# Slot tiles of a mixture of experts: w1 as the stationary operand, hidden units on partitions

## The chip, the cores and the metric

The kernel runs on one core of a Trainium2 chip. The metric is the device time of one execution in microseconds (us); it is given as the median of several runs. TensorE (PE) multiplies, VectorE (DVE) and ScalarE (ACT) work element by element, GpSimd (POOL) here issues the indirect DMAs of the slot stage, SyncE (SP) issues the other DMAs. Each engine runs its own queue in order and waits on semaphores that the others count up.

## The reference

Two layers of a perceiver block work on x, 64 x 32 tokens of 256 channels: cross attention, attention, an fp8 linear layer, cross attention with a mask, a gated mixer, and at the end a mixture of experts. Only the last one is touched:

```
router_probs = softmax(flat @ router_w + router_b)
topk_probs, topk_idx = top_k(router_probs, 2)
shared_out = gelu(flat @ sw1 + sb1) @ sw2 + sb2
h1 = gelu(einsum('td,edh->teh', flat, rw1) + rb1[None])
expert_out = einsum('teh,ehd->ted', h1, rw2) + rb2[None]
mixed = einsum('ted,te->td', expert_out, weights)
out = shared_out + mixed
```

There are 2048 tokens, 8 experts, 256 channels and 512 hidden units; all of it is float32. Each token's output needs its two best experts only.

## The kernel before

The layers run one after the other. In the last one a token is sorted to its two experts: the router's results give each pair of token and expert a place in a list, in which each expert's part is filled up to whole tiles of 128 rows. These are the slots: SLOTS = 39 tiles of 128 rows, each of one expert. The expert of a slot is known at run time only; it stands in me_owner, and expert_of(eng, i) reads it into a register of an engine (L1382: a TENSOR_LOAD and two register instructions). The weights of all experts lie in SBUF (me_w: 8 experts, w1 and w2 with 1024 elements per partition each), so a slot's weights are a part of me_w at a register's address.

For a slot i the kernel before does this:

- POOL gathers the 128 rows into one of SB = 4 row buffers (L1491), up to four slots ahead.
- PE transposes them, "turn" (2 transposes, L1395), and ACT copies the result to me_sT (L1434).
- PE multiplies: me_sT is the stationary operand, w1 streams with 512 columns, twice, as there are 256 channels (L1414, "up"). The result has the slot's rows on partitions and the hidden units along the row.
- DVE adds the expert's bias out of PSUM into me_sb (L1455); the bias table me_eb1 is the same on all partitions, 512 values an expert. ACT applies the Gelu from me_sb to me_sh (L1441).
- PE transposes the 128 x 512 hidden tile back (4 transposes, L1406), DVE copies it to me_hT (L1469).
- PE multiplies by w2 (L1422, "y": 4 matmuls of 256 columns), DVE adds the second bias into me_y (L1461, "y-add"), POOL scatters me_y to a list in HBM (L1500).

Each float32 matmul stands in the trace as two records with a weight load each. The order is written out by hand in slot_tensor, slot_scalar and slot_vector, one slot deep: PE's turn of the loop holds the transposes of slot i-1, up of slot i, y of slot i-1, and the row transposes of slot i+1. up and y alternate between two PSUM banks each, me_sT, me_sb, me_sh and me_hT between two buffers. The stage stands between the two halves of the shared expert (shared_tensor, L1313 and L1323), whose Gelu has its bias in the ACT instruction already (L1370). After the slots the sync engine loads the listed rows back and DVE mixes them into x.

Semaphores of earlier layers are used again: in the lists of the order below, ffn0_amax_ready tells that an up product is done, ffn0_q_ready that the Gelu is, mix1_out_done that a y product is, mix1_xT_ready that me_sT is filled, ffn0_scaled that the first bias is added.

Of the kernel before, what the change touches and what calls it, by code (L numbers as in the profile page):

```python
# [25 lines left out]
ALU = mybir.AluOpType  # L26
# [28 lines left out]
def build(nc, a):  # L55

    with ExitStack() as ctx:
# [1079 lines left out]
        used = {"norm_ready": "norm_ready", "xT_done": "qT_done", "xT_ready": "qT_ready", "up_done": "exponent_ready", "h_ready": "magic_ready", "down_done": "out_done", "acc_ready": "x_updated", "x_biased": "x_biased", "s_biased": "scaled", "s_h_ready": "q_ready", "s_up_done": "amax_ready", "hT_done": "added", "hT_ready": "stats_ready"}  # L1137
# [169 lines left out]
        def shared_tensor(pe, groups):  # L1307
# [20 lines left out]
            if groups[0] > 0:  # L1328
                ready(pe, "s_biased", SLOTS)
                ready(pe, "y_ready", SLOTS)  # L1330
# [53 lines left out]
        def slot_tensor(pe):  # L1384
# [15 lines left out]
            for i in range(SLOTS + 1):  # L1400
                if i > 0:
                    ready(pe, "s_h_ready", i)
                    if i > 2:
                        ready(pe, "hT_ready", i - 2)
                    for m in range(HM):
                        mm = nc.tensor.transpose(psum[:, 2 + (i - 1) % 2, m * P:(m + 1) * P], me_sh[:, (i - 1) % 2, m * P:(m + 1) * P], ident[:])  # L1406
                    mm.then_inc(me["hT_done"], 1)
                if i < SLOTS:
                    ready(pe, "sT_ready", i + 1)
                    if i >= 2:  # L1410
                        ready(pe, "s_biased", i - 1)
                    for k in range(KC):
                        w = me_w[:, bass.ds(e, 1), 0, k * HID:(k + 1) * HID].rearrange("p e c -> p (e c)")
                        mm = nc.tensor.matmul(psum[:, i % 2, :], me_sT[:, i % 2, k, :], w, start=(k == 0), stop=(k == KC - 1))  # L1414
                    mm.then_inc(me["s_up_done"], 1)
                if i > 0:
                    ready(pe, "hT_ready", i)
# [7 lines left out]
                if i + 1 < SLOTS:  # L1425
                    turn(i + 1)
                    e = expert_of(pe, i + 1)

        def slot_scalar(act):
# [5 lines left out]

            turn(0)
            for i in range(SLOTS):
                ready(act, "s_biased", i + 1)
                if i >= 2:
                    ready(act, "hT_done", i - 1)  # L1440
                nc.scalar.activation(me_sh[:, i % 2, :], me_sb[:, i % 2, :], ACT.Gelu).then_inc(me["s_h_ready"], 1)  # L1441
                if i + 1 < SLOTS:
                    turn(i + 1)

        def slot_vector(dve):
            ready(dve, "expert_ready", 1)
            dve.wait_ge(me["experts_loaded"], 16 * (E + 2))
            e = expert_of(dve, 0)
            for i in range(SLOTS + 1):
                if i < SLOTS:  # L1450
                    ready(dve, "s_up_done", i + 1)
                    if i >= 2:
                        ready(dve, "s_h_ready", i - 1)
                    b = me_eb1[:, bass.ds(e, 1), :].rearrange("p e c -> p (e c)")
                    nc.vector.tensor_tensor(me_sb[:, i % 2, :], psum[:, i % 2, :], b, ALU.add).then_inc(me["s_biased"], 1)  # L1455
                if i > 0:
                    ready(dve, "y_done", i)
                    if i > SB:
                        dve.wait_ge(y_stored[(i - 1) % SB], 16 * ((i - 1) // SB))
                    b = me_eb2[:, bass.ds(own, 1), :].rearrange("p e c -> p (e c)")  # L1460
                    nc.vector.tensor_tensor(me_y[:, (i - 1) % SB, :], psum[:, 6 + (i - 1) % 2, 0:D], b, ALU.add).then_inc(me["y_ready"], 1)  # L1461
# [440 lines left out]
```

## Time and profile before

| | us |
|---|---|
| median of 3 runs | 1125.88 |
| lowest, highest run | 1116.66, 1129.49 |
| profiled execution, its own time | 1124.76 |
| profiled execution, span | 1123.0 |

| engine | busy us | share of the span |
|---|---|---|
| PE | 977.5 | 87% |
| DVE | 695.8 | 62% |
| ACT | 422.7 | 38% |
| POOL | 313.8 | 28% |

A profile is one execution as the hardware profiler saw it. Its page gives busy times of the engines and the chain that ended last: followed back from the last instruction, at each step, to what released it or to the instruction before it on its engine. The trace behind it is asked for stretches of time (windows), for instructions in order of time (timeline), for groups by line, and for waits. PE's records are pipelined: one that lasts 379 ns can be followed by the next after 216 ns. PEclk is the TensorE clock that was granted, as a share of 2.4 GHz; it is one of two levels, 2.4 or 1.2 GHz, and the share is its mean over a stretch. The slot stage lies between 906 and 1085 us.

### The profile page before, as it was taken

The numbers are of one execution on the slowest core, as the hardware profiler recorded it, in microseconds if no ns is written. First come the engines' busy times: TensorE is split into PE (matmuls) and PEld (weight loads), VectorE is DVE, ScalarE is ACT, GpSimd is POOL, SyncE is SP. The second block draws the span as 40 slices with busy tenths as digits, with TensorE's granted clock in tenths as the row PEclk, the third lists the DMA queues.
The fourth block names the chain that finished last, engine by engine and source line by source line (L and its number), as shares of the span: only waits on it lengthen the run. The fifth ranks groups of instructions, "written<-read, shape, count | busy, mean of one in ns | idle before, by whom it ended". The sixth has DMA issues, their size and how long they took to land.

```text
span 1123.0 us, 40391 instructions
## 1 busy us (share of the span) xinstructions
PE 977.5 (87%) x16758; PEld 736.7 (66%) x16758; DVE 695.8 (62%) x1841; ACT 422.7 (38%) x1070; POOL 313.8 (28%) x328
## 2 busy tenths in 40 slices
PE   1999878998624899999999999999697889999996
PEld 0678656786412588888888888887473556666654
DVE  4688757887598366666666666666566824343435
ACT  1222213232153465655565655554343212222220
POOL 3101201110076234333333344330224034444410
PEclk9999968999756999999999999999698999999999
DMA  6002300000001011121111111200462011211124
GB/s 217 21 23 62 111 3 2 4 4 4 2 1 45 1 47 46 52 84 46 46 46 46 46 46 48 80 11 3 168 257 75 2 43 60 62 58 61 58 96 156
DMA packets 29646, 62.99 MB, mean 56 GB/s; under 512 B 5904, under 2 KB 22224, under 8 KB 26032
## 3 DMA queue, kind: packets, MB, share of 16 engines
q1 hardware_dynamic: 25744, 50.37, 12.9%
q0 software_dynamic: 3744, 10.23, 2.9%
q8 instruction: 134, 2.20, 0.8%
q14 instruction: 24, 0.20, 0.1%
HBM read 51.28 MB, written 9.31 MB: 54 GB/s over the span
## 4 chain that ended last, share of the span: by engine, by line
PE 55%; issue 5%; DVE 5%; ACT 3%; DVEq 0%; ACTq 0%; PEldq 0%
PE psum L722 13%; PE psum L1414 7%; PE psum L1422 6%; PE psum L795 6%; PE psum L784 4%; PE psum L810 3%; PE psum L1323 3%; ACT x_p L878 2%; PE psum L1313 2%; PE psum L1088 2%; PE psum L1406 2%; PE psum L643 1%; PE psum L765 1%; PE psum L820 1%; PE psum L1081 1%
## 5 line engine op out<-in xcount | busy, mean ns | idle before, releaser
L878 ACT ACTIVATE x_p<-x_s,x_nmax 128x257 f32<-128x257 f32 x256 | 127.4, 500 | 112.0 <-DVE x_nmax L911 112.0
L941 DVE COPY x_pT<-psum 128x512 f32<-128x512 f32 x128 | 88.2, 689 | 67.9 <-PE psum L795 65.5
L911 DVE CUSTOM_DVE_ANT_0 x_s<-psum,x_mask 128x257 f32<-128x257 f32 x256 | 93.6, 422 | 44.2 <-PE psum L784 43.8
L795 PE MATMUL psum<-ident,x_p 128*128 128x128 f32 x512 | 80.0, 279 | 8.0 <-ACT x_p L878 1.8
L1414 PE MATMUL psum<-me_w,me_in 128*128 x156 | 77.1, 616 | 5.1 <-ACT me_in L1434 0.6
L1422 PEld LDWEIGHTS psum<-me_w,me_out 128*128 128x128 f32 x312 | 59.2, 190 | 25.3 <-issue 19.3
L1422 PE MATMUL psum<-me_w,me_out 128*128 x312 | 73.8, 379 | 0.9 <-DVE me_out L1469 0.9
L795 PEld LDWEIGHTS psum<-ident,x_p 128*128 128x128 f32 x512 | 58.2, 141 | 19.8 <-ACT x_p L878 18.1
L968 POOL TENSOR_TENSOR x_ctx1l<-x_ctx,x_ctx1h 128x2128 fp32r<-128x2128 f32 x8 | 37.9, 4740 | 113.6 <-ACT x_ctx1h L649 113.6
L1441 ACT ACTIVATE me_sh<-me_sb 128x512 f32<-128x512 f32 x39 | 24.6, 630 | 116.7 <-DVE me_sb L1455 113.7
L968 POOL TENSOR_TENSOR x_ctx0l<-x_ctx,x_ctx0h 128x2128 fp32r<-128x2128 f32 x8 | 38.6, 4824 | 100.4 <-ACT x_ctx0h L649 100.4
L810 PEld LDWEIGHTS psum<-x_v,x_pT 128*32 128x32 f32 x4096 | 44.8, 112 | 32.8 <-DVE x_pT L941 20.1
L896 DVE TENSOR_SCALAR x_k<-psum,x_bk 128x258 f32<-128x258 f32 x128 | 57.6, 481 | 12.7 <-PE psum L722 11.7
L1500 POOL DMA_INDIRECT moe_outs<-me_out,me_goal x39 | 38.5, 987 | 96.2 <-DVE me_out L1461 96.2
L1455 DVE TENSOR_TENSOR me_sb<-psum,me_eb 128x512 f32<-128x512 f32 x39 | 27.0, 692 | 53.1 <-PE psum L1414 53.1
L995 POOL TENSOR_TENSOR x_vlbd<-x_vl,row_pick 32x256 f32<-32x256 f32 x64 | 44.8, 724 | 49.9 <-ACT x_vl L874 49.9
L810 PE MATMUL psum<-x_v,x_pT 128*32 128x16 f32 x4096 | 57.4, 186 | 0.0
L234 PE MATMUL psum<-sm_v,sm_pT 32*32 32x17 f32 x4096 | 44.4, 182 | 12.3 <-issue 10.5
L859 ACT ACTIVATE x_v<-psum 128x512 f32<-128x512 f32 x64 | 38.2, 597 | 43.0 <-PE psum L722 43.0
L234 PEld LDWEIGHTS psum<-sm_v,sm_pT 32*32 32x32 f32 x4096 | 40.0, 107 | 20.9 <-issue 17.8
L1491 POOL DMA_INDIRECT me_in<-moe_rows,me_token x39 | 37.9, 973 | 50.8 <-DVE me_token L1302 33.8
L1414 PEld LDWEIGHTS psum<-me_w,me_in 128*128 128x128 f32 x156 | 26.4, 189 | 32.6 <-issue 32.6
(274 smaller groups left out, 2506.9 us busy)
## 6 DMA issues: line engine op xcount, KB each, us to landing
x_ctx<-in_ctx SPq DMA_DIRECT2D x16, 1064.0 KB, 5.0
me_w<-in_moe_w SPq DMA_DIRECT2D x8, 1024.0 KB, 12.4
me_got<-moe_outs SPq DMA_DIRECT2D x8, 512.0 KB, 8.6
x_mask<-in_mask SPq DMA_DIRECT2D x16, 128.5 KB, 3.6
x<-in_x SPq DMA_DIRECT2D x4, 512.0 KB, 5.5
sm_cT<-in_ctx SPq DMA_DIRECT2D x16, 128.0 KB, 2.1
me_eb<-in_moe_eb SPq DMA_DIRECT2D x1, 2048.0 KB, 24.3
moe_rows<-me_xn SPq DMA_DIRECT2D x4, 512.0 KB, 2.9
```

What stands on the lines that cost most here:

```text
L234: mm = nc.tensor.matmul(psum[strip(b), O, h * DO:(h + 1) * DO], sm_pT[strip(b), u, h * S:(h + 1) * S], sm_v[strip(b), u, h, :], start=True ...
L722: mm = nc.tensor.matmul(out, v, w, start=(first and n == 0), stop=(last and n == len(pairs) - 1), **kw)
L784: mm = nc.tensor.matmul(psum[S * j:S * (j + 1), 2 + rg, 0:SK], x1_qs[rows, par, half, m, b * S:(b + 1) * S], x1_k[rows, b % 2, m, 0:SK], s ...
L795: mm = nc.tensor.transpose(psum[:, 6, (2 * r + k) * P:(2 * r + k + 1) * P], x1_p[:, column(b, CB * c + r), k * P:(k + 1) * P], ident[:])
L810: mm = nc.tensor.matmul(psum[S * j:S * (j + 1), 7, n * DH:(n + 1) * DH], x1_pT[:, c, r, k, j * S:(j + 1) * S], x1_v[:, b % 2, k, (j * G + ...
L878: nc.scalar.activation(x1_p[:, n, :], x1_s[:, rg, :], ACT.Exp, bias=x1_nmax[:, par, n:n + 1], scale=-1.0, accum_out=x1_sum[:, par, n:n + 1 ...
L896: nc.vector.tensor_scalar(x1_k[:, b % 2, m, :], kv_bank(n)[:, 0:SP], x1_bk[:, m:m + 1], None, ALU.add).then_inc(x1[f"kv{n % 2}_free"], 1)
L911: nc.vector.tensor_tensor_reduce(out=x1_s[:, rg, :], in0=psum[:, 2 + rg, 0:SK], in1=x1_mask[par][:, b, :], scale=1.0, scalar=-2 * MASKED, ...
L941: nc.vector.tensor_copy(x1_pT[:, c].rearrange("p r k s -> p (r k s)"), psum[:, 6, :]).then_inc(x1["pT_ready"], 1)
L968: nc.gpsimd.tensor_tensor(low[:], x1_ctx[:], high[:].bitcast(F32), ALU.subtract).then_inc(x1["ctx_split"], 1)
L1414: mm = nc.tensor.matmul(psum[:, i % 2, :], me_sT[:, i % 2, k, :], w, start=(k == 0), stop=(k == KC - 1))
L1422: mm = nc.tensor.matmul(psum[:, 6 + (i - 1) % 2, 0:D], me_hT[:, (i - 1) % 2, m, :], w, start=(m == 0), stop=(m == HM - 1))
```

## The change

The first product of a slot is turned round: blocks of w1 are loaded as the stationary operand, 128 channels by 128 hidden units, and the slot's rows (me_sT, 128 columns) are streamed. Its result has the hidden units on partitions, which is the form that the second product reads. So the four transposes of the hidden tile and their copy go; the bias lies along partitions and moves into ACT's Gelu, one instruction for each of the four blocks of 128 units (m), from PSUM straight into me_hT. The bias table me_eb1 shrinks to 4 values per partition and expert. ACT now reads the expert of a slot too.

The stationary blocks don't come from me_w at a register's address: DVE copies a slot's w1 (1024 elements per partition) into one of two fixed buffers first. These are me_sb and me_sh under the name me_up. A new semaphore name, up_w_ready, counts the copies; it takes the place of s_biased (ffn0_scaled). PE's loop turn is now: up of slot i, the row transposes of slot i+1, y of slot i-1.

```diff
@@ slot_tensor
             for i in range(SLOTS + 1):
+                if i < SLOTS:
+                    ready(pe, "sT_ready", i + 1)
+                    ready(pe, "up_w_ready", i + 1)
+                    if i >= 2:
+                        ready(pe, "s_h_ready", i - 1)
+                    for m in range(HM):
+                        for k in range(KC):
+                            mm = nc.tensor.matmul(psum[:, i % 2, m * P:(m + 1) * P], me_up[i % 2][:, k * HID + m * P:k * HID + (m + 1) * P],
+                                                  me_sT[:, i % 2, k, :], start=(k == 0), stop=(k == KC - 1), skip_group_check=True)
+                    mm.then_inc(me["s_up_done"], 1)
+                    if i + 1 < SLOTS:
+                        turn(i + 1)
                 if i > 0:
                     ready(pe, "s_h_ready", i)
-                    if i > 2:
-                        ready(pe, "hT_ready", i - 2)
-                    for m in range(HM):
-                        mm = nc.tensor.transpose(psum[:, 2 + (i - 1) % 2, m * P:(m + 1) * P], me_sh[:, (i - 1) % 2, m * P:(m + 1) * P], ident[:])
-                    mm.then_inc(me["hT_done"], 1)
-                if i < SLOTS:
-                    ready(pe, "sT_ready", i + 1)
-                    if i >= 2:
-                        ready(pe, "s_biased", i - 1)
-                    for k in range(KC):
-                        w = me_w[:, bass.ds(e, 1), 0, k * HID:(k + 1) * HID].rearrange("p e c -> p (e c)")
-                        mm = nc.tensor.matmul(psum[:, i % 2, :], me_sT[:, i % 2, k, :], w, start=(k == 0), stop=(k == KC - 1))
-                    mm.then_inc(me["s_up_done"], 1)
-                if i > 0:
-                    ready(pe, "hT_ready", i)
                     if i > 2:
                         ready(pe, "y_ready", i - 2)
@@ slot_scalar
             for i in range(SLOTS):
-                ready(act, "s_biased", i + 1)
-                if i >= 2:
-                    ready(act, "hT_done", i - 1)
-                nc.scalar.activation(me_sh[:, i % 2, :], me_sb[:, i % 2, :], ACT.Gelu).then_inc(me["s_h_ready"], 1)
+                e = expert_of(act, i)
                 if i + 1 < SLOTS:
                     turn(i + 1)
+                ready(act, "s_up_done", i + 1)
+                if i >= 2:
+                    ready(act, "y_done", i - 1)
+                for m in range(HM):
+                    ins = nc.scalar.activation(me_hT[:, i % 2, m, :], psum[:, i % 2, m * P:(m + 1) * P], ACT.Gelu,
+                                               bias=me_eb1[:, bass.ds(e, 1), m:m + 1].rearrange("p e m -> p (e m)"))
+                ins.then_inc(me["s_h_ready"], 1)
@@ slot_vector
+            def up_weights(i):
+                e = expert_of(dve, i)
+                if i >= 2:
+                    ready(dve, "s_up_done", i - 1)
+                nc.vector.tensor_copy(me_up[i % 2], me_w[:, bass.ds(e, 1), 0, :].rearrange("p e c -> p (e c)")).then_inc(me["up_w_ready"], 1)
+                return e
+
+            after = up_weights(0)
+            for i in range(SLOTS):
+                e = after
                 if i + 1 < SLOTS:
-                    e = expert_of(dve, i + 1)
-                if i < SLOTS:
-                    ready(dve, "hT_done", i + 1)
-                    if i >= 2:
-                        ready(dve, "y_done", i - 1)
-                    nc.vector.tensor_copy(me_hT[:, i % 2].rearrange("p m s -> p (m s)"), psum[:, 2 + i % 2, :]).then_inc(me["hT_ready"], 1)
+                    after = up_weights(i + 1)
+                ready(dve, "y_done", i + 1)
+                if i >= SB:
+                    dve.wait_ge(y_stored[i % SB], 16 * (i // SB))
+                b = me_eb2[:, bass.ds(e, 1), :].rearrange("p e c -> p (e c)")
+                nc.vector.tensor_tensor(me_y[:, i % SB, :], psum[:, 6 + i % 2, 0:D], b, ALU.add).then_inc(me["y_ready"], 1)
@@ build and layout
-            me_eb1 = scratch("me_eb1", [P, E, HID])
+            me_eb1 = scratch("me_eb1", [P, E, HM])
+            me_up = [v[:].rearrange("p i c -> p (i c)") for v in (me_sb, me_sh)]
-    out["moe1_eb1"] = wide(f["L1_ffn_rb1"]).reshape(P, E, HID)
+    out["moe1_eb1"] = np.ascontiguousarray(f["L1_ffn_rb1"].reshape(E, HM, P).transpose(2, 0, 1))
```

Where the instructions stand now is best seen in the order in which each engine gets them. PE first, in the middle of the stage, in the kernel before: the end of one y product (L1422), the row transposes (L1395), the expert's register (L1382), the four transposes of the hidden tile (L1406), the next up product (L1414).

```order
L1422 ISA
L1422 MATMUL psum<-me_w,me_out 128x256
L1395 MATMUL psum<-ident,me_in 128x128 [waits mix1_xT_ready,moe1_row_loaded3]
L1395 MATMUL psum<-ident,me_in 128x128
L1382 TENSOR_LOAD me_owner
L1382 ISA x2
L1406 MATMUL psum<-ident,me_sh 128x128 [waits ffn0_stats_ready,ffn0_q_ready]
L1406 MATMUL psum<-ident,me_sh 128x128 x3
L1414 ISA [waits ffn0_scaled,mix1_xT_ready]
L1414 MATMUL psum<-me_w,me_in 128x512
L1414 ISA
L1414 MATMUL psum<-me_w,me_in 128x512
```

Six transposes and a register load lie between a y product and the next up product (ffn0_stats_ready tells that me_hT is filled). The same place in the changed kernel: the end of the y product of slot 0 (now L1419), the expert's register, the up product of slot 2 (L1408) out of the buffer me_sb, the row transposes of slot 3, the beginning of the y product of slot 1.

```order
L1419 ISA
L1419 MATMUL psum<-me_w,me_out 128x256
L1382 TENSOR_LOAD me_owner
L1382 ISA x2
L1408 MATMUL psum<-me_in,me_sb 128x128 [waits ffn0_q_ready,ffn0_scaled,mix1_xT_ready]
L1408 MATMUL psum<-me_in,me_sb 128x128 x7
L1395 MATMUL psum<-ident,me_in 128x128 [waits mix1_xT_ready,moe1_row_loaded3]
L1395 MATMUL psum<-ident,me_in 128x128
L1419 ISA [waits ffn0_q_ready]
L1419 MATMUL psum<-me_w,me_out 128x256
```

The up product of a slot now follows the y product of the slot two before directly, the row transposes stand behind it, and it waits for ffn0_scaled, which now counts DVE's copies of w1. On DVE, the kernel before in the middle of the stage: the first bias (L1455), the second bias of the slot before (L1461), the copy of the hidden tile (L1469).

```order
L1455 ISA [waits ffn0_q_ready,ffn0_amax_ready]
L1455 TENSOR_TENSOR me_sb<-psum,me_eb 128x512
L1461 ISA [waits moe1_y_stored0,mix1_out_done]
L1461 TENSOR_TENSOR me_out<-psum,me_eb 128x256
L1382 TENSOR_LOAD me_owner
L1382 ISA x2
L1469 COPY me_out<-psum 128x512 [waits mix1_out_done,ffn0_added]
```

Each of these three waits for another group of PE (ffn0_added tells that the hidden tile is transposed). DVE in the changed kernel, from the y-add of slot 0 on (now L1467), with the copies of w1 for slots 2 and 3 (L1455) into me_sb and me_sh:

```order
L1467 ISA [waits mix1_out_done]
L1467 TENSOR_TENSOR me_out<-psum,me_eb 128x256
L1382 TENSOR_LOAD me_owner
L1382 ISA x2
L1455 ISA [waits ffn0_amax_ready]
L1455 COPY me_sb<-me_w 128x1024
L1467 ISA [waits mix1_out_done]
L1467 TENSOR_TENSOR me_out<-psum,me_eb 128x256
L1382 TENSOR_LOAD me_owner
L1382 ISA x2
L1455 ISA [waits ffn0_amax_ready]
L1455 COPY me_sh<-me_w 128x1024
```

Between two y-adds there is now one copy; the copy for slot i+2 stands behind the y-add of slot i, which waits for PE's y product of slot i (mix1_out_done).

## Rows read from the trace of the kernel before

**Rows 1.** The page: busy time of each engine, then the chain's shares.
```profile
PE 977.5 (87%) x16758; PEld 736.7 (66%) x16758; DVE 695.8 (62%) x1841; ACT 422.7 (38%) x1070; POOL 313.8 (28%) x328
...
PE 55%; issue 5%; DVE 5%; ACT 3%; DVEq 0%; ACTq 0%; PEldq 0%
```

**Rows 2.** Windows of the slot stage: busy us (count) by engine, PEclk, DMA, GB/s.
```profile
915.77:1077.21 161.44, 156.99 (x648) 105.01 (x649) 65.07 (x108) 36.47 (x72) 68.58 (x70) 1.00 0.18 58
```

**Rows 3.** Chain of waits, slot stage: start us, us, what.
```profile
915.77 1.98 PE psum L1414 x4
...
1077.21 1.98 PE psum L1414 x4
...
1084.93 13.97 PE psum L1313 x32
```

**Rows 4.** Timeline of one slot: start us, us, engine, line, operation [idle before it <- releaser].
```profile
980.37 1.89 PE L1422 MATMUL psum<-me_w,me_out 128*128 x8
...
982.10 0.38 PE L1395 MATMUL psum<-ident,me_in 128*128 128x128 f32 x2
...
982.31 0.60 PE L1406 MATMUL psum<-ident,me_sh 128*128 128x128 f32 x4
982.40 0.42 DVE L1461 TENSOR_TENSOR me_out<-psum,me_eb 128x256 f32<-128x256 f32 x1 [1.03 <-PE psum L1422]
...
983.04 1.98 PE L1414 MATMUL psum<-me_w,me_in 128*128 x4
983.11 0.99 POOL L1500 DMA_INDIRECT moe_outs<-me_out,me_goal  x1 [2.22 <-DVE me_out L1461]
983.13 0.69 DVE L1469 COPY me_out<-psum 128x512 f32<-128x512 f32 x1 [0.30 <-PE psum L1406]
...
984.40 0.97 POOL L1491 DMA_INDIRECT me_in<-moe_rows,me_token  x1 [0.30 <-issue]
```

**Rows 5.** Chain of waits in the convolution taps (L1088), columns as in rows 3.
```profile
806.92 4.02 PE psum L1088 x36
```

**Rows 6.** Register work on DVE's queue (L1382, L1455): ns min/median/max, starts.
```profile
L1382 DVEq TENSOR_LOAD <-me_owner x39: 300/304/550, 904.8 to 1077.0; - x39
L1382 DVEq FUSED_REGOPS  x39: 190/190/207, 905.4 to 1077.3; - x39
...
L1455 DVEq FUSED_REGOPS  x39: 57/57/57, 909.4 to 1079.2; - x39
```

**Rows 7.** DVE between SBUF tiles, by line: busy us, mean ns | idle before.
```profile
L523 DVE TENSOR_SCALAR f_magic<-f_xn 128x256 int32<-128x256 int32 x16 | 3.8, 284 | 0.4
...
L1237 DVE TENSOR_TENSOR me_sb<-me_pr 128x1024 f32<-128x1024 f32 x1 | 1.2, 1226 | 0.0
...
L478 DVE CAST f_int<-f_bits 128x512 int32<-128x512 uint8 x1 | 0.4, 428 | 6.8 <-DMA f_bias<-in_ffn_bias 6.8
```

**Rows 8.** Chain of waits where the slot stage begins.
```profile
905.70 0.42 DVE x L1378
906.12 0.25 issue
```

**Rows 9.** ACT by line: the Gelu with bias of the shared expert.
```profile
L1370 ACT ACTIVATE me_h<-psum,me_b 128x512 f32<-128x512 f32 x16 | 10.6, 685 | 15.9 <-PE psum L1313 15.9
```

**Rows 10.** L152 on DVE beside L1484 on POOL: ns min/median/max, first and last start.
```profile
L152 DVE TENSOR_SCALAR me_xn<-x,ln_mv,ln_rstd x16: 405/811/821, 850.3 to 860.5; 128x256 f32<-128x256 f32 x16
...
L1484 POOL TENSOR_TENSOR x<-x,me_b x16: 723/771/775, 850.9 to 861.9; 128x256 f32<-128x256 f32 x16
```

**Rows 11.** Windows with their granted clock, columns as in rows 2.
```profile
276.00:300.00 24.00, 19.20 (x557) 14.22 (x556) 13.34 (x32) 3.81 (x8) 0.00 (x0) 0.82 0.01 3
136.00:140.00 4.00, 2.53 (x13) 2.01 (x13) 2.45 (x6) 1.01 (x2) 1.75 (x2) 1.00 0.02 4
140.00:148.00 8.00, 6.54 (x269) 4.84 (x268) 6.81 (x16) 1.40 (x3) 0.00 (x0) 1.00 0.01 2
148.00:152.00 4.00, 2.95 (x107) 2.10 (x105) 1.59 (x4) 0.00 (x0) 0.00 (x0) 0.51 0.02 4
```

More of the change, by code:

```diff
@@ L1135, in build @@
             "weights_loaded", "experts_loaded", "lT_done", "lT_ready", "logits_read", "exp_ready", "slots_ready", "rows_written", "stored", "mixed")}
-        used = {"norm_ready": "norm_ready", "xT_done": "qT_done", "xT_ready": "qT_ready", "up_done": "exponent_ready", "h_ready": "magic_ready", "down_done": "out_done", "acc_ready": "x_updated", "x_biased": "x_biased", "s_biased": "scaled", "s_h_ready": "q_ready", "s_up_done": "amax_ready", "hT_done": "added", "hT_ready": "stats_ready"}
+        used = {"norm_ready": "norm_ready", "xT_done": "qT_done", "xT_ready": "qT_ready", "up_done": "exponent_ready", "h_ready": "magic_ready", "down_done": "out_done", "acc_ready": "x_updated", "x_biased": "x_biased", "up_w_ready": "scaled", "s_h_ready": "q_ready", "s_up_done": "amax_ready"}
         me.update({s: f8[was] for s, was in used.items()})
@@ L1328, in shared_tensor @@
             if groups[0] > 0:
-                ready(pe, "s_biased", SLOTS)
+                ready(pe, "s_h_ready", SLOTS)
                 ready(pe, "y_ready", SLOTS)
@@ L1425, in slot_tensor @@
                 if i + 1 < SLOTS:
-                    turn(i + 1)
                     e = expert_of(pe, i + 1)
@@ L1434, in turn @@
                 nc.scalar.activation(me_sT[:, i % 2].rearrange("p k s -> p (k s)"), psum[:, 4 + i % 2, 0:D], ACT.Copy).then_inc(me["sT_ready"], 1)
+            ready(act, "expert_ready", 1)
+            act.wait_ge(me["experts_loaded"], 16 * (E + 2))
             turn(0)
             for i in range(SLOTS):
-                ready(act, "s_biased", i + 1)
-                if i >= 2:
-                    ready(act, "hT_done", i - 1)
-                nc.scalar.activation(me_sh[:, i % 2, :], me_sb[:, i % 2, :], ACT.Gelu).then_inc(me["s_h_ready"], 1)
+                e = expert_of(act, i)
                 if i + 1 < SLOTS:
                     turn(i + 1)
+                ready(act, "s_up_done", i + 1)
[5 more added lines that the diff above has]
+                ins.then_inc(me["s_h_ready"], 1)
         def slot_vector(dve):
@@ L1447, in slot_vector @@
             dve.wait_ge(me["experts_loaded"], 16 * (E + 2))
-            e = expert_of(dve, 0)
-            for i in range(SLOTS + 1):
-                if i < SLOTS:
-                    ready(dve, "s_up_done", i + 1)
-                    if i >= 2:
[L1453 to L1461, printed above, removed]
-                own = e
-                if i + 1 < SLOTS:
-                    e = expert_of(dve, i + 1)
-                if i < SLOTS:
-                    ready(dve, "hT_done", i + 1)
-                    if i >= 2:
-                        ready(dve, "y_done", i - 1)
-                    nc.vector.tensor_copy(me_hT[:, i % 2].rearrange("p m s -> p (m s)"), psum[:, 2 + i % 2, :]).then_inc(me["hT_ready"], 1)
+            def up_weights(i):
[7 more added lines that the diff above has]
+                e = after
+                if i + 1 < SLOTS:
+                    after = up_weights(i + 1)
[4 more added lines that the diff above has]
+                nc.vector.tensor_tensor(me_y[:, i % SB, :], psum[:, 6 + i % 2, 0:D], b, ALU.add).then_inc(me["y_ready"], 1)
         def mix_experts(dve, tokens):
```

## The prediction, made before the changed kernel ran

> **What bounds the kernel now.** I read the page first: TensorE (PE) is busy for 87% of the span and holds 55% of the chain that ended last; no other engine holds more than 5% of it [rows 1]. The change touches one stage, the 39 slot tiles, so the next view is the windows of that stage. From the up product of slot 2 to that of slot 38 PE is busy for 156.99 of 161.44 us at a granted clock of 1.00; VectorE (DVE), ScalarE (ACT) and GpSimd (POOL) are busy for 65, 36 and 69 us [rows 2]. So the stage is a PE queue that hardly waits. The chain view gives its pitch: slot 2's up product starts at 915.77 and slot 38's at 1077.21, so 36 slots take 161.44 us, 4.484 us each, and the shared expert's second half starts 7.72 us after the last of those, at 1084.93 [rows 3]. The timeline of one slot shows what fills the 4.48 us: the second product (L1422, "y") from 980.37 to 982.10, two row transposes from 982.10, four transposes of the hidden tile from 982.31, and the first product (L1414, "up") from 983.04 [rows 4]. Every wait of DVE and ACT lies beside this PE work. The stage is paid by PE's queue, and by whatever makes that queue wait.
>
> **The change on PE.** Removed per slot: the four transposes of L1406. Changed: up is now 8 matmuls with 128 columns each, which is 16 records with a weight load each, in place of 4 records of 512. The trace has the same shape in the taps of L1088: 36 records in 4.02 us, 0.1117 each [rows 5], so up takes 16 x 0.1117 = 1.79 us (before: 1.98 in the chain). The row transposes (982.31 - 982.10 = 0.21) and y (982.10 - 980.37 = 1.73) stay [rows 4]. If PE never waited, a slot would cost 1.79 + 0.21 + 1.73 = 3.73 us, 0.75 less than now. That is the gain on offer: 36 x 0.75 = 27 us.
>
> **The change on DVE, and the wait it makes.** Two 512-wide DVE operations per slot go (0.69 each); a copy W of one expert's w1, 1024 elements per partition, comes. DVE is far from full, so what counts is its place. The rows of the order in the section on the change say: DVE runs y-add of slot 0, W(2), y-add of slot 1, W(3), and so on; PE runs up(i+1), rows, y(i), up(i+2). So W(i+2) stands behind the y-add of slot i (A), A waits for y(i), and up(i+2), which waits for W(i+2), stands directly behind y(i) on PE. Two buffers don't help, as the free buffer is filled only behind A. Each slot has one closed ring: y(i), A, W(i+2), up(i+2), and PE has nothing to do from y to up. Before, DVE's add of L1455 and its copy of L1469 each had a whole PE group beside them.
>
> What the ring costs, from the end of y's stream to the first matmul of up:
> - 0.16: the last y matmul ends at 980.37 + 1.89 = 982.26 where the next one could begin at 982.10 [rows 4].
> - 0.14 to A's start at 982.40, and 0.42 for A itself [rows 4].
> - 0.40 from A's end to W. Behind A, DVE already reads the next slot's expert (TENSOR_LOAD 0.30, register work 0.19), and the copy of L1469 starts 983.13 - 982.82 = 0.31 behind A [rows 4, 6]; W's source lies at a register's address, which adds a register instruction of 0.06 and its spacing, some 0.1. Bounds 0.31 and 0.45.
> - 0.72 for W. No SBUF-to-SBUF copy of 1024 f32 stands in the trace. One-source DVE operations between SBUF tiles take 0.284 for 256 elements of 4 bytes and 0.428 for 512 (from one byte to four), 0.5625 ns an element, so 0.428 + 512 x 0.5625 ns = 0.72; a two-source operation of 1024 takes 1.226 [rows 7]. W has one source, so I take 0.72; bounds 0.43 and 1.23.
> - 0.25 from the end of a DVE operation to the start of the matmul that waited for it, weight load included: L1378 ends at 906.12 and the transposes start 0.25 later [rows 8]. As there, up waits for several semaphores. Lower bound 0.14, the hop from PE to DVE above.
>
> Sum 0.16 + 0.14 + 0.42 + 0.40 + 0.72 + 0.25 = 2.09 us. A slot takes 3.73 + 2.09 = 5.82 us instead of 4.48: 36 x (5.82 - 4.484) = +48.1 us.
>
> **Edits that cost nothing.** ACT: one Gelu of 512 becomes four of 128 with bias from PSUM. L1370 needs 0.685 for 512 with bias [rows 9]; four pieces take between that and 4 x 0.69 = 2.7. Gelu(i) follows up(i) and is wanted by y(i), behind a whole ring with up(i+1): 0.21 + 1.73 + 2.09 + 1.79 + 0.21 = 6.0 us of cover, and without it the same 0.7 to 2.7 would join the ring. The bias table falls from 2 MB to 16 KB; it is loaded ahead of the stage and PE's chain holds no wait for it: no gain. POOL's scatter (0.99), its gather (0.97) and the 0.30 between them [rows 4] fill 2.3 of 5.82 us, and the row buffers run four slots ahead. Ramp: W(0) starts when DVE's last shared add ends (906.12) and is done before 907.3, about when up(0) starts now: 0. Tail: from up(38) to the shared group 1.79 + 1.73 + 1.73 + 0.16 + 0.14 + 0.42 + 0.25 = 6.2 us against 7.72 [rows 3]: -1.5 us, since no W stands there. Behind it all is unchanged.
>
> **Sum.** The profiled execution took 1124.76 us (span 1123.0), 1.1 under the median of the three runs, which spread from 1116.66 to 1129.49. 1124.76 + 48.1 - 1.5 = 1171.4, so I say 1171 us.
>
> **Rivals.**
> *W and POOL hold each other up.* The trace has one stage where a one-source DVE operation runs beside GpSimd: L152 takes 0.405 while POOL has not begun and 0.811 in the median beside POOL's adds of 0.771 [rows 10]: DVE waits for POOL there. In the new loop A releases the scatter, which starts 983.11 - 982.82 = 0.29 behind A [rows 4], while W wants to start 0.40 behind it. If the scatter's 0.99 us shut W out altogether, W would start at 1.28 instead of 0.40: +0.88 a slot, +32 us, 1203 us. Against it: POOL's instruction there is an add that streams SBUF, while the scatter only writes descriptors, and no row shows DVE beside it.
> The Trainium skill, "SBUF — State Buffer", section "Who interferes with whom", says that a VectorE copy of this kind and a GpSimd instruction shut each other out for a whole instruction, whichever started first; by that rule, with the scatter first, it is the 1203 us, and with W first only POOL is late, which costs nothing. The rows of L152 agree for an add; no run here shows it for a scatter.
> A milder form of the same: W runs at the 1.23 us of a two-source operation: 36 x 0.51 = +18, 1190 us.
>
> *The clock falls.* PE would stand for about 2 us in every 5.8. In the trace PE is busy for 2.53 of 4 us from 136 on and the clock stays at 1.00 until 148; then, behind 6.54 busy of 8 us, it stands at 0.51; over 276 to 300 us, with PE busy for 80%, the mean is 0.82 [rows 11]. At 0.82 the 3.73 us of PE work become 4.55: 36 x 0.82 = +30 us, 1201 us. For it: the new stage is idler than that stretch. Against it: the idle pieces are short and even, and the rows show both outcomes.
>
> *Faster.* If W ran ahead of A, PE alone would set the pitch: 3.73 us, 36 x -0.75 - 1.5, about 1096 us. It decides at a dead time of 4.484 - 3.73 = 0.75 us between y and up. But the fixed pieces without W (0.16 + 0.14 + 0.42 + 0.40 + 0.25 = 1.37) are over that already, and the order of the rows allows no other path. That the change leaves the time where it is would need just this 0.75 by chance.
>
> **Chances and range.** The ring at full clock with W near 0.72: 0.50; its own range is 1160 to 1178 (W from 0.60 to 0.85 is -4 to +5 us, the hop and the register gap at their lower bounds take off 4 and 3, the gap at its upper one adds 2). W held up by POOL or at the slower rate: 0.22. The clock: 0.23. Faster: 0.03; no net change: 0.02. The predicted time is that of the first, 1171. The lower end is the ring with all small bounds (W at 0.43, the hop at 0.14, the gap at 0.31: 1171 - 10 - 4 - 3 = 1154), the upper end takes in both slower cases up to 1205. One per cent, 11 us, is about what a measurement of this kernel can tell from no change: faster 0.03, within it 0.03, slower 0.94.
>
> **What would show it.** In the changed kernel's timeline each up group should be preceded by an idle piece of about 2 us on PE that W (L1455) ended, W should start about 0.4 behind the y-add, and the pitch of up groups should be 5.8 us with the clock at 1.00. A W of over 1.5 us that ends with a scatter shows the POOL rival; up groups of 3 us, the clock. If PE's idle pieces before up are under 0.75 us, or are ended by something other than W, the ring is wrong and so is this prediction.

## The result, and the profile after

The changed kernel takes 1172.42 us in the median of ten runs (1163.67 to 1180.13). Ten runs of the kernel before, taken on the same chip, have a median of 1125.22 (1115.56 to 1129.49). So the medians differ by 47.2 us, 4.2%, and the forecast was 1171. The ratio is 1.0443, with a 95% interval of 1.0398 to 1.0489; it is not the quotient of the medians, as it is taken over the fast runs alone, without the slow one of 1180.13 us. The change makes the kernel slower.

The page of the changed kernel, busy time by engine and then the chain's shares, answers to [rows 1]:

```profile
PE 958.8 (83%) x17070; PEld 756.6 (65%) x17070; DVE 668.8 (58%) x1802; ACT 438.8 (38%) x1187; POOL 314.8 (27%) x328
...
PE 52%; issue 10%; DVE 5%; ACT 3%; DVEq 0%; ACTq 0%; PEldq 0%
```

PE has 19 us less work, and DVE 27 us less, in a kernel that is longer. What grew in the chain is "issue", from 5% to 10%: time in which the engine waited for nothing that the profile shows. The window of the slot stage, from the up product (now L1408) of slot 2 to that of slot 38, columns as in [rows 2]:

```profile
910.54:1117.56 207.02, 144.55 (x937) 125.57 (x937) 40.28 (x72) 51.04 (x180) 69.30 (x71) 0.99 0.14 45
```

PE was busy for all but 4.5 of 161.44 us; now it is busy for 144.55 of 207.02. The chain shows where it stands, first at the start of the stage, then at its end (columns as in [rows 3]):

```profile
908.83 1.71 issue
910.54 2.02 PE psum L1408 x16
912.56 0.22 PE psum L1395 x2
912.78 1.73 PE psum L1419 x8
914.51 2.07 issue
...
1117.56 2.02 PE psum L1408 x16
1119.58 3.46 PE psum L1419 x16
1123.04 0.67 issue
1123.71 6.67 PE psum L1313 x15
```

Each slot is an up product, two row transposes, a y product (now L1419) and an idle piece of 1.71 us behind it. The 36 slots take 207.02 us, 5.75 each in the mean. Thirty-two of them take 5.67 or 5.68; three take 6.02 to 6.04, and one 7.32. From the last up to the shared expert it is 1123.71 - 1117.56 = 6.15 us, where it was 7.72 [rows 3]. So the stage grew by 45.6 us and its tail shrank by 1.6. Behind L1313 nothing changed (38.0 and 38.1 us).

The two profiled spans differ by less, 1161.7 - 1123.0 = 38.7 us. The rest is ahead of the stage: the first up product starts 5.3 us earlier in this execution (902.10 instead of 907.36), behind stages that the change does not touch. In the profiles of the experiments it starts between 901.7 and 913.4, so this is a spread from run to run. The profiled execution was at the lower end of the changed kernel's runs, with 1163.53 us.

The timeline of one slot, and below it four rows of the next slot, columns as in [rows 4]:

```profile
999.63 0.38 PE L1419 MATMUL psum<-me_w,me_out 128*128 x1
...
1000.16 0.42 DVE L1467 TENSOR_TENSOR me_out<-psum,me_eb 128x256 f32<-128x256 f32 x1 [4.22 <-PE psum L1419]
1000.86 0.99 POOL L1498 DMA_INDIRECT moe_outs<-me_out,me_goal  x1 [3.41 <-DVE me_out L1467]
1000.92 0.69 DVE L1455 COPY me_sb<-me_w 128x1024 f32 x1 [0.34 <-issue]
1001.68 1.86 PEld L1408 LDWEIGHTS psum<-me_in,me_sb 128*128 128x128 f32 x16 [2.08 <-issue]
1001.72 2.02 PE L1408 MATMUL psum<-me_in,me_sb 128*128 128x128 f32 x16 [1.71 <-issue]
...
1003.79 1.89 PE L1419 MATMUL psum<-me_w,me_out 128*128 x8
...
1005.83 0.42 DVE L1467 TENSOR_TENSOR me_out<-psum,me_eb 128x256 f32<-128x256 f32 x1 [4.22 <-PE psum L1419]
1006.53 1.22 POOL L1498 DMA_INDIRECT moe_outs<-me_out,me_goal  x1 [3.41 <-DVE me_out L1467]
1006.94 0.69 DVE L1455 COPY me_sh<-me_w 128x1024 f32 x1 [0.69 <-issue]
```

The forecast ring can be read down the rows: y ends (1000.01), the y-add A runs (1000.16 to 1000.58), the copy W of L1455 runs (1000.92 to 1001.61), and the next up starts at 1001.72. Two things differ from the forecast's picture. PE's idle piece of 1.71 us is put down to "issue", not to W; the times fit W, and yet the row does not say so. And in the second slot W starts 0.69 instead of 0.34 behind A, beside a scatter (L1498) of 1.22 us instead of 0.99. The experiments take up both.

### The profile page after: what moved, and what is told of

It is laid out like the page before. It is cut to its first block, busy times and chain, and to the rows that moved or that the text cites. A ratio compares the mean times of both kernels' runs of the same rounds, so it can differ in the third digit from the quotient of the medians.

```text
span 1161.7 us, 41180 instructions
## 1 busy us (share of the span) xinstructions
PE 958.8 (83%) x17070; PEld 756.6 (65%) x17070; DVE 668.8 (58%) x1802; ACT 438.8 (38%) x1187; POOL 314.8 (27%) x328
## 4 chain that ended last, share of the span: by engine, by line
PE 52%; issue 10%; DVE 5%; ACT 3%; DVEq 0%; ACTq 0%; PEldq 0%
PE psum L722 12%; PE psum L1408 7%; PE psum L1419 6%; PE psum L795 6%; PE psum L784 4%; PE psum L810 3%; PE psum L1323 3%; ACT x_p L878 2%; PE psum L1088 2%; PE psum L1313 2%; PE psum L643 2%; PE psum L765 1%; PE psum L820 1%; PE psum L1081 1%; PE psum L1195 1%
## 5 line engine op out<-in xcount | busy, mean ns | idle before, releaser
L1467 DVE TENSOR_TENSOR me_out<-psum,me_eb 128x256 f32<-128x256 f32 x39 | 16.6, 425 | 165.7 <-PE psum L1419 165.7
L1430 ACT ACTIVATE me_in<-psum 128x256 f32<-128x256 f32 x39 | 14.9, 383 | 179.0 <-PE psum L1395 179.0
L1498 POOL DMA_INDIRECT moe_outs<-me_out,me_goal x39 | 39.2, 1005 | 139.4 <-DVE me_out L1467 139.4
L1419 PE MATMUL psum<-me_w,me_out 128*128 x312 | 73.6, 379 | 0.0
L1408 PE MATMUL psum<-me_in,me_sb 128*128 128x128 f32 x320 | 40.5, 280 | 33.0 <-issue 32.4
L1408 PE MATMUL psum<-me_in,me_sh 128*128 128x128 f32 x304 | 40.0, 287 | 32.2 <-issue 31.7
L1408 PEld LDWEIGHTS psum<-me_in,me_sb 128*128 128x128 f32 x320 | 37.2, 191 | 40.3 <-issue 39.5
L1408 PEld LDWEIGHTS psum<-me_in,me_sh 128*128 128x128 f32 x304 | 36.8, 198 | 39.2 <-issue 38.4
L1419 PEld LDWEIGHTS psum<-me_w,me_out 128*128 128x128 f32 x312 | 56.3, 190 | 6.1
```

Source lines behind the costliest of these rows:

```text
L1408: mm = nc.tensor.matmul(psum[:, i % 2, m * P:(m + 1) * P], me_up[i % 2][:, k * HID + m * P:k * HID + (m + 1) * P], me_sT[:, i % 2, k, :], ...
L1419: mm = nc.tensor.matmul(psum[:, 6 + (i - 1) % 2, 0:D], me_hT[:, (i - 1) % 2, m, :], w, start=(m == 0), stop=(m == HM - 1))
```

## The experiments

The theory is the ring of the forecast: up waits for W, W stands in DVE's queue behind A, and A waits for y. Two rivals remained. In the first, PE's idle piece is PE's own (register reads, weight loads, or many semaphores to wait for; "issue" would be the literal truth), and W happens to end just before it does. In the second, the price comes from W and the scatter holding each other up. The kernels are the changed kernel with one edit each, except the fifth, which is the kernel before with one edit. e5 and e6 ran on another chip than the rest, each beside the kernel before on that chip.

**W one slot ahead (e1).** The buffer of W(i+2) is free once up(i) is done, long before y(i). This edit makes DVE copy before it waits for y(i):

```diff
-            after = up_weights(0)
+            own = [up_weights(0), up_weights(1)]
             for i in range(SLOTS):
-                e = after
-                if i + 1 < SLOTS:
-                    after = up_weights(i + 1)
+                e = own.pop(0)
+                if i + 2 < SLOTS:
+                    own.append(up_weights(i + 2))
                 ready(dve, "y_done", i + 1)
```

> The changed kernel with one edit on VectorE: the copy W of slot i+2 stands ahead of the y-add of slot i instead of behind it, so it waits only for the up product of slot i. Nothing is left out. Ring theory (y of slot i, its y-add, W of slot i+2, up of slot i+2): the ring is open, TensorE never waits in the middle of the stage, and the pitch of the slots falls from 5.67 us to 1.79 + 0.21 + 1.73 = 3.73 us, at most 3.9; the time falls to about 1097 us, under that of the kernel before. Rival 1, TensorE's own queue (the expert's register load between y and up, which the profile calls issue): that load stays where it is, so the pitch stays at 5.67 and the time at 1172. Rival 2, copy and scatter hold each other up: the copy still meets scatters, so its mean grows over 0.69 us and the pitch is over 4.5.

It takes 1095.21 us (four runs, 1093.35 to 1097.18) against 1125.27 of the kernel before: a ratio of 0.9744, interval 0.971 to 0.9778. Chain, then the window of its stage (columns as above):

```profile
963.62 1.78 PE psum L1408 x16
965.41 0.22 PE psum L1395 x2
965.63 1.73 PE psum L1419 x8
967.36 1.78 PE psum L1408 x16
```
```profile
914.95:1049.29 134.34, 134.34 (x938) 126.91 (x936) 40.29 (x72) 51.18 (x180) 68.92 (x70) 1.00 0.22 70
```

PE is busy for all 134.34 us, 3.732 a slot: the forecast's 3.73 for a PE that never waits. DVE's operations are as many as in the changed kernel (72, 40.3 us); only the order is another. Its timeline shows the slack that W has now:

```profile
960.04 0.42 DVE L1467 TENSOR_TENSOR me_out<-psum,me_eb 128x256 f32<-128x256 f32 x1 [2.27 <-PE psum L1419]
...
960.80 0.69 DVE L1455 COPY me_sh<-me_w 128x1024 f32 x1 [0.34 <-issue]
...
963.46 1.95 PE L1408 MATMUL psum<-me_in,me_sh 128*128 128x128 f32 x16
```

W still starts 0.34 behind an add and takes 0.69, but ends at 961.49, 1.97 us before the up product that reads it. PE reads the same registers and loads the same weights as in the changed kernel, and its idle piece is gone: the first rival falls. The trace of the changed kernel can say it too. PE's queue has the wait ahead of the up product of 1001.72 as an instruction of its own (L1146, the helper that waits), behind the register reads of L1382, which end at 997.69 (ns: lowest, median, highest; first and last start in us):

```profile
L1146 PEldq EVENT_SEMAPHORE  x1: 3914/3914/3914, 997.7 to 997.7; - x1
```

It waits for the Gelu of two slots before and for W. It ends at 1001.66, 0.05 us behind the end of W (1001.61) and 0.03 ahead of the first weight load, and from slot 2 to slot 38 it ends 0.05 behind the end of W every time. So "issue" stands here for a wait that W ends.

The edit shows that the place of W sets the loss, not yet that the ring's length is the sum of its parts. For that:

**W twice, in the ring (e2).** The second copy waits for the first.

```diff
+                link(dve, nc.vector.tensor_copy(me_up[i % 2], me_w[:, bass.ds(e, 1), 0, :].rearrange("p e c -> p (e c)")))
                 nc.vector.tensor_copy(me_up[i % 2], me_w[:, bass.ds(e, 1), 0, :].rearrange("p e c -> p (e c)")).then_inc(me["up_w_ready"], 1)
```

> The changed kernel with W made twice, the second copy waiting for the first; nothing is left out, the same values are written twice. Ring theory: the copy is on the path of every slot, so the pitch grows by the copy and its wait, 0.69 + 0.07 = 0.76 us, to 6.43 us, and the time by 36 x 0.76 = 27 us to about 1199. Rival 1, TensorE's own queue: VectorE has 4 us of idle time in a slot, so the pitch stays at 5.67. Rival 2, scatter: the second copy runs into the scatter and one of them grows by up to 0.7 us, pitch up to 7.1.

It takes 1215.03 us (one run). The median pitch is 6.405 us, 0.73 more than in the changed kernel, which is one W and its spacing (0.69 and 0.04 in the rows below). So PE waits for W, one for one. The time is 16 us over what was expected of that. Timeline rows of the copies, chain, and windows (the stage, then the up product that starts at 929.35 with what is around it):

```profile
1044.64 0.69 DVE L1455 COPY me_sb<-me_w 128x1024 f32 x1 [0.34 <-issue]
1045.37 0.69 DVE L1456 COPY me_sb<-me_w 128x1024 f32 x1
```
```profile
926.56 2.79 issue
929.35 3.42 PE psum L1408 x16
...
934.72 2.44 issue
```
```profile
922.59:1169.06 246.47, 158.16 (x936) 139.19 (x937) 65.25 (x108) 51.05 (x180) 70.70 (x70) 0.93 0.12 38
```
```profile
929.00:933.00 4.00, 3.65 (x19) 3.68 (x20) 0.25 (x1) 0.00 (x0) 1.03 (x1) 0.59 0.20 66
```

Nearly all of these 16 us are TensorE's clock. It falls ten times in this stage, for 3.4 us each time (the last window has the first of them), and each of the ten slots takes 7.8 to 8.0 us instead of 6.4, 15.3 us together. Two slots more, 3 and 17, are longer by 0.35 us. The stage has a mean granted clock of 0.93. In the changed kernel, with 1.71 us of idle time instead of 2.44, there is one such fall. So the forecast's second rival is real, only farther off than the changed kernel stands.

**W before A (e3).** The copy is moved ahead of the y-add, still behind the wait for y; the expert's register reads go ahead of that wait.

```diff
+                if i + 2 < SLOTS:
+                    later = expert_of(dve, i + 2)
                 ready(dve, "y_done", i + 1)
+                if i + 2 < SLOTS:
+                    up_weights(i + 2, later)
...
                 nc.vector.tensor_tensor(me_y[:, i % SB, :], psum[:, 6 + i % 2, 0:D], b, ALU.add).then_inc(me["y_ready"], 1)
```

> The changed kernel with the two VectorE instructions behind the wait for y exchanged: wait for y of slot i, then W of slot i+2, then the y-add of slot i; the expert's register is read ahead of the wait. Nothing is left out. Ring theory: the ring keeps W and loses the y-add (0.42) and the register gap (0.34, of which a wait and a register instruction of about 0.05 stay): dead time 0.16 + 0.15 + 0.05 + 0.69 + 0.10 = 1.15 us, pitch 1.86 + 0.21 + 1.73 + 1.15 = 4.95 us, time about 1146. Rival 1, TensorE's own queue: 5.67 as before. Rival 2, scatter: the copy now runs ahead of the scatter, so whatever they cost each other is gone too, and the copy is at its shortest; if its mean stays 0.69 there was nothing to lose.

It takes 1139.84 us (one run). Timeline:

```profile
999.83 0.69 DVE L1454 COPY me_sh<-me_w 128x1024 f32 x1 [3.88 <-PE psum L1419]
1000.44 0.42 DVE L1468 TENSOR_TENSOR me_out<-psum,me_eb 128x256 f32<-128x256 f32 x1
1000.63 2.02 PE L1408 MATMUL psum<-me_in,me_sh 128*128 128x128 f32 x16 [0.94 <-issue]
1001.14 0.99 POOL L1500 DMA_INDIRECT moe_outs<-me_out,me_goal  x1 [2.64 <-DVE me_out L1468]
```

PE's idle piece falls from 1.71 to 0.94 us, by 0.77; A and the gap behind it, which no longer stand in the ring, are 0.42 + 0.34 = 0.76. The pitch is 4.908 in all slots, where 4.95 was expected. W ends 0.11 before up starts, as in the changed kernel, and no scatter lies beside it: the scatters take 0.97 to 1.00, and no copy is late. So A is in the changed kernel's ring with its whole length, and W needs 0.69 with or without a scatter beside it.

**W twice, one slot ahead (e4).** The second copy of e2 put into e1.

> Both edits of the two first runs: the copy ahead of the y-add, and made twice. Nothing is left out. Ring theory: with the ring open VectorE needs 0.42 + 2 x 0.72 + 0.6 of register work, some 2.5 us of a slot of 3.73, so the second copy costs nothing: pitch as in the run with the copy ahead, within 0.1 us. If VectorE's whole work and not its place were what counts, the pitch would grow by 0.76 us. Rival 2, scatter: more copy time meets more scatters, POOL's instructions grow by some tenths, but POOL has 1.5 us to spare in a slot.

It takes 1088.48 us (one run), and its stage as long as in e1:

```profile
908.24:1042.58 134.34, 134.34 (x937) 126.91 (x936) 65.31 (x108) 51.19 (x180) 71.15 (x70) 1.00 0.22 70
```

DVE is busy for 65.31 us instead of 40.29, POOL for 71.15 instead of 68.92 (a gather beside the second copy takes 1.04 us instead of 0.97), and none of it costs anything. That the time lies below e1's is no gain of the second copy: slot 2's up product starts 6.7 us earlier in this run (908.24 instead of 914.95). The same copy that cost 26 us of pitch in e2 (36 x 0.73) is free here. As long as DVE has room, what one of its instructions costs in this stage is decided by its place.

**The kernel before, with its row copies earlier (e5).** e1 gains 0.75 us a slot over the kernel before, but the four removed transposes account for only 0.44 of it, and up got longer rather than shorter, counted by its records (16 of 0.11 us instead of 4 of 0.43). Either the rest was a wait of the old up product for its rows (copied by ACT behind the Gelu), or a matmul that streams 512 columns from a register's address is slow. This edit moves the row transposes ahead of y on PE, and the row copy ahead of the Gelu on ACT; registers and shapes stay.

```diff
                     mm.then_inc(me["s_up_done"], 1)
+                    if i + 1 < SLOTS:
+                        turn(i + 1)
...
                 own = e
                 if i + 1 < SLOTS:
-                    turn(i + 1)
                     e = expert_of(pe, i + 1)
...
             for i in range(SLOTS):
+                if i + 1 < SLOTS:
+                    turn(i + 1)
                 ready(act, "s_biased", i + 1)
...
                 nc.scalar.activation(me_sh[:, i % 2, :], me_sb[:, i % 2, :], ACT.Gelu).then_inc(me["s_h_ready"], 1)
-                if i + 1 < SLOTS:
-                    turn(i + 1)
```

> The kernel before with one move: the row transposes of slot i+1 stand ahead of the y product of slot i-1 instead of behind it, as in the changed kernel, and ScalarE copies them ahead of the Gelu of slot i. Nothing is left out. It asks what of the 0.75 us between 4.48 and 3.73 belongs to the transposes of the hidden tile and what to waiting for the copied rows. Theory: in the kernel before up waits for the row copy that stands just ahead of it (ends 982.90, up's first load 983.03), which costs the 0.12 us of issue and the 0.23 by which up's 1.98 us exceeds four records at the pace of the shared expert (13.97 / 32 x 4 = 1.75). Then the pitch falls by 0.35 to 4.13 us and the time by 12.6 us to about 1112. Rival: up's 1.98 us is the price of streaming w1 from a register's address; then 0.12 goes at most, pitch 4.36, time about 1121, and the fixed buffers of the change were needed for the rest.

It takes 1109.92 us (four runs, 1108.37 to 1120.93) against 1123.71 of the kernel before on this chip: a ratio of 0.9887, interval 0.9797 to 0.9976. These times leave the size of the gain open; the chain of the profile gives it:

```profile
1001.67 0.44 PE psum L1406 x4
1002.11 1.72 PE psum L1414 x4
1003.83 0.22 PE psum L1395 x2
1004.05 1.73 PE psum L1424 x8
1005.78 0.44 PE psum L1406 x4
```

The pitch falls from 4.484 to 4.103 us. Up follows the hidden transposes at once, where the chain of the kernel before has 0.12 us of "issue" between them in each slot, and takes 1.72 us instead of 1.98 [rows 3]: 0.38 together. Streaming from a register's address is not slow; the old up product was waiting for its rows. So 0.38 of the 0.75 us that the change offers was to be had without it, and the rest, 0.37, is the 0.44 of the transposes less the 0.07 by which the new up (1.79) is longer than the old one without its wait (1.72).

**The register reads before the wait (e6).** W stays behind A, but the expert's number is read before DVE waits for y.

```diff
+                if i + 2 < SLOTS:
+                    later = expert_of(dve, i + 2)
                 ready(dve, "y_done", i + 1)
...
                 nc.vector.tensor_tensor(me_y[:, i % SB, :], psum[:, 6 + i % 2, 0:D], b, ALU.add).then_inc(me["y_ready"], 1)
+                if i + 2 < SLOTS:
+                    up_weights(i + 2, later)
```

> The changed kernel with only the expert's register load moved ahead of the wait for y; y-add, then W as there. Nothing is left out. Ring theory: the gap from the y-add to W falls from 0.34 to about 0.10 us (one register instruction for the address stays), so the pitch falls by 0.24 to 5.43 us in the median and the time by 9 us. Rival 2, scatter: if W then starts ahead of the scatter's start (0.28 behind the y-add), the late copies that three slots show (0.35 us each) go too, and the scatter gets longer instead. If the gap is set by something other than the register load, the pitch stays at 5.67.

It takes 1153.11 us (one run). Timeline, then the scatters by line (ns: lowest, median, highest), of this kernel and of the changed one:

```profile
1000.82 0.42 DVE L1466 TENSOR_TENSOR me_out<-psum,me_eb 128x256 f32<-128x256 f32 x1 [4.22 <-PE psum L1419]
1001.16 0.68 DVE L1454 COPY me_sb<-me_w 128x1024 f32 x1
1001.52 1.18 POOL L1500 DMA_INDIRECT moe_outs<-me_out,me_goal  x1 [2.79 <-DVE me_out L1466]
1001.95 2.02 PE L1408 MATMUL psum<-me_in,me_sb 128*128 128x128 f32 x16 [1.27 <-issue]
```
```profile
L1500 POOL DMA_INDIRECT moe_outs<-me_out,me_goal x39: 969/1181/1346, 917.3 to 1113.4; - x39
```
```profile
L1498 POOL DMA_INDIRECT moe_outs<-me_out,me_goal x39: 969/987/1241, 909.7 to 1123.9; - x39
```

The gap between A and W was expected to shrink and goes altogether: W starts 0.08 us before A's recorded end. The pitch is 5.242, 0.43 less than in the changed kernel, and the register reads were thus worth all of the 0.34 and a little more. Now W starts ahead of the scatter, and the scatter takes 1.18 us in the median instead of 0.99, while W takes its 0.68. The second rival's effect exists, and it falls on POOL, which has room for it. One expectation failed: the late slots did not go. Slots 3, 19 and 35 are longer in this run too; the part on W and POOL below takes this up.

## Why the prediction was right

**The ring, and what is in it.** The step that made the forecast, that W stands behind A, A behind y, and up behind W, is what the runs show: open the ring and PE never waits (e1); lengthen W in it and the pitch follows by the same 0.73 us (e2); take A out and the pitch falls by A and the gap behind it (e3). What the forecast said of the profile was right on place and size of the idle piece (1.71 us and 0.16 of draining matmuls ahead of it), and wrong on its name. It wanted W named as what ended it; the trace names "issue", and only the wait in PE's queue (in e1's part above) shows W. Up waits for several semaphores, as the forecast itself had said of the row with 0.25 us of "issue" [rows 8], and it should have expected the same label here.

**The terms.** Where the forecast had 5.82 us a slot, thirty-two of thirty-six slots take 5.67:

| term | forecast | in the changed kernel | from |
|---|---|---|---|
| up, rows, y | 1.79 + 0.21 + 1.73 | 1.86 + 0.21 + 1.73 | 1001.72, 1003.58, 1003.79, then y's end less the drain |
| drain of y | 0.16 | 0.16 | |
| y to A, A | 0.14 + 0.42 | 0.15 + 0.42 | 1000.01, 1000.16, 1000.58 |
| A to W | 0.40 | 0.34 | 1000.58, 1000.92 |
| W | 0.72 | 0.69 | 1000.92, 1001.61 |
| W to up | 0.25 | 0.11 | 1001.61, 1001.72 |
| sum | 5.82 | 5.67 | |

The largest miss is the hop from W to up. The 0.25 of [rows 8] belongs to another matmul with another set of waits, and the lower bound that the forecast gave, 0.14, was the better value. Up is longer by 0.07, all of it in its first record, which takes 0.35 us where the other fifteen take 0.28. Its weight load starts 0.03 us ahead of it; in e1, where PE doesn't stand still, the load starts 0.21 ahead, beside the last matmul of y. That this is the reason is read from the rows and not tested. The price of W, extrapolated over a factor of two from operations of 256 and 512 elements, came out 0.03 high.

**The sum.** Thirty-six slots at 5.67 us would be 5 us less than forecast. Three late copies of 0.35 us and the slot of 7.32 us (1.65 over the others) give half of that back, so that the stage is 207.0 us against 209.5. The forecast had neither in its sum, so that part of the closeness is luck. The tail was -1.5 by forecast and is -1.6. Against the profile of before the stage and the tail together make +44.0 us, forecast +46.6. The median of ten runs is 1.4 us from the forecast, but that closeness is not all merit either: the medians differ by 47.2, the profiles by 38.7, and what lies ahead of the stage moves by several us from run to run.

**The edits that cost nothing.** ACT's four Gelu pieces, by line (ns: lowest, median, highest):

```profile
L1443 ACT ACTIVATE me_out<-psum,me_eb x156: 358/370/389, 904.7 to 1120.5; 128x128 f32<-128x128 f32 x156
```

The four overlap and take 1.13 us a slot together (1004.27 to 1005.40 in the changed kernel), inside the 0.7 to 2.7 of the forecast, and e1, where they have two us less of cover in every slot, shows no wait for them. The start of the stage is as before: from the first up product to the third it takes 8.44 us (902.10 to 910.54), where it took 8.41 (907.36 to 915.77), so the ramp is 0 as forecast.

One reading of the kernel before was off: a PE queue that hardly waits. The stage loses 0.38 us a slot, 13.7 us, to the wait for the rows (e5), where PE's idle time shows 4.5 [rows 2]. It does not touch the sum, which measures the pitch before as it is.

**W and POOL.** The forecast gave 32 us to this rival; the runs show nothing of it on PE's path. In the common slot the scatter starts 0.06 us ahead of W and shuts nothing out: W starts 0.34 behind A with a scatter beside it, in e1 too, and e6 shows that the 0.34 are the register reads. The forecast also held that no row shows DVE beside the scatter. [rows 4] have one: a copy out of PSUM from 983.13 on beside the scatter of 983.11, and they take their 0.69 and 0.99. With W first (e6) the scatter grows by 0.19. The Trainium skill, "SBUF — State Buffer", section "Who interferes with whom", would have had W blocked for the scatter's whole instruction in the common slot; the trace does not agree, and the measurement decides. The same page, under "A bandwidth-pool intuition that's wrong (but worth ruling out)", has a DMA that GpSimd issues end about 115 ns behind a VectorE copy that blocked it. In the three slots with a late W that fits: the scatter of 1006.53 ends at 1007.75, 0.12 behind W's end at 1007.63. In e6 it doesn't (1002.70 against 1001.84).

The three late copies (W of slots 3, 19 and 35) are not the scatter's doing. The same three slots are longer in e6, by 0.37, 0.17 and 0.17 us, in e2 it is slots 3 and 17, and in e1 the copy for slot 3 is late but costs nothing. In slot 3 of e2 and of e6 the time is lost ahead of A, when the scatter has not been released yet. In e2:

```profile
927.05 0.42 DVE L1468 TENSOR_TENSOR me_out<-psum,me_eb 128x256 f32<-128x256 f32 x1 [4.57 <-PE psum L1419]
```

A starts 0.49 us behind the end of y (926.56) instead of 0.15. With its register and semaphore instructions counted in, DVE's queue stops for 0.40 to 0.42 us, instead of about 0.05, behind its 2941st, 3069th and 3197th record, 128 apart, in the changed kernel, in e1, in e3 and in e6 (in e2 behind the first two), whatever instruction comes next. In e1 and e3 the stops cost PE nothing. In all of them a transfer of 8192 bytes of a DMA queue that the page calls "instruction" starts 1.06 us behind the beginning of the stop (1.33 once). That points at the loading of DVE's instructions, but no run changes it, so the cause is not shown.

**The clock.** The forecast gave 30 us to a clock of 0.82. In the changed kernel the stage has 0.99, with one fall, in the up product of slot 35:

```profile
1098.90:1102.60 3.70, 3.70 (x18) 3.70 (x19) 0.00 (x0) 0.00 (x0) 0.98 (x2) 0.54 0.22 71
```

This window, columns as above, is that product: 3.70 us with PE busy throughout, at 0.54, so mostly at the lower level of 1.2 GHz. The copy ahead of it is one of the three late ones, so PE had stood for 2.06 us instead of 1.71; behind the other two the clock held. With 2.44 us of idle time a slot it falls ten times in thirty-six slots (e2). So the rival was near: 0.73 us more in the ring brought ten falls and 15 us, half of what the forecast had priced.

**Faster.** The forecast priced a W that runs ahead of A at 1096 us, and the kernel that does this takes 1095.21. Its condition was also right: in the changed kernel the pieces without W come to 0.16 + 0.15 + 0.42 + 0.34 + 0.11 = 1.18 us (forecast 1.37), over 0.75. Even the shortest ring that was tried (e3, with 0.94 us of idle time) leaves the stage longer than in the kernel before, 176.7 us against 161.4.

## What to carry to other kernels

A second buffer helps only if the instruction that fills it can be issued when the buffer is free. Where the fill stands in its engine's queue behind an instruction that waits for the consumer's next step, the two engines take turns, and every instruction of the ring is paid in full; read the order of both queues side by side and look for a closed path before counting what an edit saves. Here one copy with its register reads, moved from behind a wait to ahead of it, turned 4.4% slower into 2.6% faster, with the same work on every engine.

## What the runs showed of the hardware

- A wait that is released last by a VectorE copy can stand in the trace as "issue". The rows that prove it are a kernel in which the copy is longer and the wait grows by as much (e2), one in which the copy is earlier and the wait is gone (e1), and the semaphore wait in PE's own queue, which ends 0.05 us behind the copy in each of 37 slots of the changed kernel.
- The register reads for an address cost nothing where they run while VectorE waits (e6), and 0.34 us where they stand between two VectorE operations (the changed kernel). A TensorE product of 512-column matmuls that streams from a register's address takes 1.72 us for 4 records when nothing else holds it (e5).
- A VectorE copy of 128x1024 f32 between SBUF tiles takes 0.69 us, and 0.68 to 0.70 with a scatter or a gather of GpSimd beside it. The scatter takes 0.99 us, 1.18 when the copy starts 0.36 us ahead of it, and 1.22 to 1.24 when the copy starts 0.41 to 0.43 behind it.
- VectorE's queue stops for 0.40 to 0.42 us at places 128 records apart, the same in the changed kernel, e1, e3 and e6, and 1.06 us after a stop begins a transfer of 8192 bytes of an "instruction" queue starts (1.33 once).
- Idle pieces of 2.44 us in a pitch of 6.4 brought the clock down to the lower level ten times in 36 slots, for 3.4 us each; pieces of 1.71 in 5.67 did so once, behind one of 2.06; pieces of 1.27 (e6) and of 0.94 (e3) never did.
